# Experts: on GpSimd, the root of a tile before the scatter of an older tile and the gather of a later one

## The chip, the core and the metric

The kernel runs on one core of one Trainium2 chip. The metric is the device time of one execution in microseconds (us); a run gives one such time, and the median of several runs is quoted. The engines are named as in the profile: PE (TensorE, matrix products; PEld is its weight load), DVE (VectorE), ACT (ScalarE), POOL (GpSimd) and SP (SyncE, which only issues DMAs here).

## What is computed

One decoder layer on 8 sequences of 224 tokens, 512 features each: self-attention, cross-attention to a context of 750 positions, and a mixture of experts, each followed by a residual sum and a layer norm. The part that matters here is the mixture. Of its reference:

```
probs = softmax(x_flat @ Wr + br)
topk_w, topk_idx = top_k(probs, 2)          # of 16 experts
h = x_flat @ W1[e] + b1[e]
h = layernorm(h) * g1[e] + be1[e]           # needs 1 / sqrt(var + eps) of each row
h = gelu(h)
expert_out = h @ W2[e] + b2[e]
y = sum over the two chosen experts of weight * expert_out
```

The kernel computes only the two chosen experts of each token.

## The kernel before, in words

The program runs stage after stage: self-attention, cross-attention in two halves, the output projection with the router, then `experts` (which holds `routing`), then `combine`. The change lies in `experts`, from about 2150 us to 2505 us of the profile.

**Tiles.** Each token goes to two experts, so there are 3584 pairs. They are sorted by expert into 43 tiles of 128 rows, each of one expert (`N = SLOT_TILES = 43`). Tiles are taken alternately from the first and the second half of the list (`tile`), so even and odd steps each have their own expert and their own weight buffer, and a buffer is loaded again only when its expert changes: SP issues the load at every step, with a condition that makes it move nothing when the expert is the same.

**One tile's way.** POOL gathers the 128 rows of the tile from DRAM by an indirect DMA (`gather`, L1912; software descriptors, one of four buffers, `AHEAD = 4`). PE transposes them (L2051), ACT (L1955) and DVE (L2007) split them into a high and a low part. PE multiplies with W1 (the first layer, `ex_h`: a bias product at L2036 and twelve products of L89 to L91). DVE takes the moments (L2017, L2022). POOL computes the inverse root of the variance in three small operations: add eps (L82), power (L84), and minus mean times root (L1936); together they are called the root here. ACT norms the tile (L1958). PE transposes the result (L2067), ACT applies the GELU (L1973) and splits it (L1977, DVE's part is L2027). PE multiplies with W2 (the second layer, `ex_y_bank`). ACT copies the result out of PSUM (L1964, one of two buffers), and POOL scatters its rows to DRAM by an indirect DMA (`scatter`, L1921). W2 arrives in full precision and is split per tile by ACT (L1969) and DVE (L2025, 128 x 2048 elements); W1 was split in an earlier stage and arrives in both parts, 2 MB a load (L1870); W2 is 1 MB a load (L1878).

**Order on each engine.** Every engine runs its own program in order, and semaphores join them. At step i:

- PE: transposes of tile i+1, first layer of i, transposes of the normed tile i-1, second layer of i-2.
- ACT: split of i+1, norm of i-1, copy-out of i-3 (which first waits until the scatter of i-5 has landed, since it reuses its buffer), split of W2 for i-1, GELU of i-1 and its split.
- DVE: split of i+1, moments of i, split of W2 for i-1 (L2025), split of the GELU of i-1 (L2027).
- SP: load of W1 for tile i+1, issued when the first layer of i-1 is done (L1870), then gains and biases (L1885) and W2 (L1878) for i-1.
- POOL, written out by hand (L1924 to L1937): scatter of i-3, gather of i+3, root of i. A scatter waits until its tile has been copied out and until the scatter before it has landed (`y_stored`, L1917 on); a gather waits until PE has read the buffer that it fills.

```python
            for i in range(N + 3):
                if i >= 3:
                    scatter(i - 3)
                if i and i + AHEAD - 1 < N:
                    gather(i + AHEAD - 1)
                if i < N:
                    pool.wait_ge(mv_ready, i + 1)
```

Of the kernel before, what the change touches and what calls it, by code (L numbers as in the profile page):

```python
# [78 lines left out]
def pool_inverse_root(pool, y, v, minus_half, eps, done, count, alone):  # L79

    own_instruction(pool, alone)
    pool.tensor_scalar(v, v, eps, 1.0, ALU.add, ALU.mult).then_inc(done, 1)  # L82
    pool.wait_ge(done, count + 1)
    pool.tensor_tensor(y, v, minus_half, ALU.pow).then_inc(done, 1)  # L84
# [9 lines left out]
def own_instruction(eng, counter):  # L94


    eng.sem_inc(counter, 1)
# [1652 lines left out]
def experts(nc, earlier, x2_rows, w1_split, b1, ffn_gb, w2, b2, y_rows):  # L1750
# [11 lines left out]
    N = SLOT_TILES  # L1762
    with ExitStack() as stack:
# [9 lines left out]
        AHEAD = 4  # L1773
# [48 lines left out]
        def tile(u, p, d=0):  # L1822

            return u + (p + d) // 2 + (N + 1) // 2 * ((p + d) % 2)
# [14 lines left out]
        @block.gpsimd  # L1839
        def _(pool):  # L1840

            pool.memset(bias_raw[:], 0.0).then_inc(zeroed, 1)
            make_identity(pool, ident[:], ident_done)
            pool.iota(row_expert[:], pattern=[[0, SLOT]], base=0, channel_multiplier=1,
                      allow_small_or_imprecise_dtypes=True).then_inc(setup_pool, 1)
            pool.memset(minus_half[:], -0.5).then_inc(ident_done, 1)
            pool.wait_ge(ident_done, 3)
# [57 lines left out]
        @block.gpsimd  # L1905
        def _(pool):
            def gather(i):
                pool.wait_ge(codes_ready, 2)
                if i >= AHEAD:
                    pool.wait_ge(xT_full, i - AHEAD + 1)  # L1910
                t = tile(i // 2, i % 2)
                pool.indirect_dma_start(x[i % AHEAD][:], None, x2_rows,  # L1912
                                        bass.IndirectOffsetOnAxis(ap=token_i[:, t:t + 1].bitcast(U32), axis=0))\
                    .then_inc(x_loaded[i % AHEAD], 16)

            def scatter(i):
                pool.wait_ge(y_ready, i + 1)  # L1917
                if i:
                    pool.wait_ge(y_stored[(i - 1) % 2], 16 * ((i - 1) // 2 + 1))
                t = tile(i // 2, i % 2)  # L1920
                pool.indirect_dma_start(y_rows, bass.IndirectOffsetOnAxis(ap=code_i[:, t:t + 1].bitcast(U32), axis=0),  # L1921
                                        y[i % 2][:], None).then_inc(y_stored[i % 2], 16)

            for i in range(AHEAD):  # L1924
                gather(i)
            for i in range(N + 3):
                if i >= 3:
                    scatter(i - 3)
                if i and i + AHEAD - 1 < N:
                    gather(i + AHEAD - 1)  # L1930
                if i < N:
                    pool.wait_ge(mv_ready, i + 1)
                    pool_inverse_root(pool, rs[i % 2][:, 0:1], mv[:, 1:2], minus_half[:], LN_EPS, root_done, i * 2, waits_alone)
                    pool.wait_ge(root_done, i * 2 + 2)
                    own_instruction(pool, waits_alone)
                    pool.tensor_scalar(rs[i % 2][:, 1:2], mv[:, 0:1], rs[i % 2][:, 0:1], -1.0, ALU.mult, ALU.mult)\  # L1936
                        .then_inc(norm_ready, 1)  # L1937
            for p in range(2):
                pool.wait_ge(y_stored[p], 16 * ((N + 1 - p) // 2))

# [282 lines left out]
```

## Time and profile before

| | us |
|---|---|
| median of 3 runs | 2571.32 |
| lowest and highest of them | 2568.0, 2575.32 |
| the profiled execution | 2572.0 |
| its span, first to last instruction | 2570.5 |
| PE busy in the span | 2288.4 (89%) |
| DVE busy | 1438.6 (56%) |
| ACT busy | 1063.5 (41%) |
| POOL busy | 921.2 (36%) |

The profile is of one execution. Times in it are microseconds from the first instruction; L12 is line 12 of the kernel. A row of the timeline gives the start, the duration, the engine, the line, the operation, what it writes and reads, and in brackets how long its engine sat idle before it and what ended that wait. Busy shares are averages over stages with different limits, so the expert stage has to be read by itself. For a DMA that POOL issues, the duration is that of writing its descriptors; the landing is told apart.

### The profile page before, as it was taken

The page shows a single profiled execution, that of the slowest core. Times are in us where ns is not written, and L with a number is a line of the kernel's source. Part 1 is how long each engine was busy: PE and PEld are TensorE (multiplying, and loading weights), DVE is VectorE, ACT ScalarE, POOL GpSimd, SP SyncE. Part 2 cuts the span into 40 slices and gives each one's busy share as a digit, 9 for nine tenths or more (in the row PEclk, how much of TensorE's full clock was granted, in tenths as well). Part 3 has the DMA queues.
Part 4 walks back from the last instruction along what each step waited for, and adds up shares of the span by engine and source line. Part 5 has one row for each costly group of instructions (what it writes and reads, how often), then busy time and mean ns, then how long its engine had stood idle before and what let it go on. Part 6 is the DMA issues. An engine that isn't in the chain of part 4 may idle for free. (4 is left out here: it accounts for less than half of the span.)

```text
span 2570.5 us, 41030 instructions
## 1 busy us (share of the span) xinstructions
PE 2288.4 (89%) x13671; PEld 2060.8 (80%) x13671; DVE 1438.6 (56%) x2760; ACT 1063.5 (41%) x2017; POOL 921.2 (36%) x861
## 2 busy tenths in 40 slices
PE   6999769999999999976999999999996984989980
PEld 5989759899899899865989989989986763767760
DVE  4444347456466466453745745646646666656656
ACT  2111125345355354342634534535534112767761
POOL 4666424134143143222413414414311222555650
PEclk9999889999999999988999999999998986999995
DMA  7777541120120110004112012012001424776437
GB/s 243 242 240 235 196 164 27 44 69 13 56 69 12 57 53 28 22 13 160 27 43 69 21 49 69 12 57 65 16 22 61 141 80 169 282 247 230 153 111 229
DMA packets 138990, 263.29 MB, mean 102 GB/s; under 512 B 16021, under 2 KB 85765, under 8 KB 136741
## 3 DMA queue, kind: packets, MB, share of 16 engines
q1 hardware_dynamic: 118452, 189.05, 23.1%
q0 software_dynamic: 20192, 72.89, 8.2%
q8 instruction: 44, 0.72, 0.1%
q10 hardware_dynamic: 272, 0.39, 0.0%
q14 instruction: 30, 0.24, 0.0%
HBM read 273.17 MB, written 70.91 MB: 134 GB/s over the span
## 5 line engine op out<-in xcount | busy, mean ns | idle before, releaser
L869 POOL TENSOR_SCALAR xa_probs<-xa_probs,xa_stat 112x752 f32<-112x752 f32 x256 | 228.6, 896 | 1040.2 <-DVE xa_stat L1083 1040.2
L89 PE MATMUL xa_ring<-xa_ctx_hi,xa_wk_hi 128*128 128x376 f32 x1024 | 346.3, 338 | 58.0 <-POOL xa_ctx_lo L857 50.3
L90 PE MATMUL xa_ring<-xa_ctx_lo,xa_wk_hi 128*128 128x376 f32 x1024 | 345.1, 337 | 0.0
L91 PE MATMUL xa_ring<-xa_ctx_hi,xa_wk_lo 128*128 128x376 f32 x1024 | 344.6, 337 | 0.0
L952 ACT ACTIVATE xa_probs<-xa_scores,xa_stat 112x752 f32<-112x752 f32 x256 | 227.6, 889 | 210.4 <-DVE xa_stat L1073 202.9
L89 PE MATMUL xa_ring<-xa_wv_hi,xa_ctx_hi 128*128 128x512 f32 (+1 forms) x768 | 303.7, 395 | 4.4 <-DVEq L719 3.4
L91 PE MATMUL xa_ring<-xa_wv_hi,xa_ctx_lo 128*128 128x512 f32 (+1 forms) x768 | 302.5, 394 | 0.0
L90 PE MATMUL xa_ring<-xa_wv_lo,xa_ctx_hi 128*128 128x512 f32 (+1 forms) x768 | 302.2, 394 | 0.0
L1042 DVE TENSOR_TENSOR xa_v<-xa_ring,xa_v 128x512 fp32r<-128x512 f32 x96 | 66.3, 691 | 415.2 <-ACT xa_v L927 402.2
L927 ACT CAST xa_v<-xa_ring 128x512 fp32r<-128x512 f32 x96 | 56.3, 586 | 459.0 <-PE xa_ring L91 369.8
L89 PEld LDWEIGHTS xa_ring<-xa_ctx_hi,xa_wk_hi 128*128 128x128 f32 x1024 | 195.0, 190 | 59.7 <-issue 50.7
L1070 DVE TENSOR_REDUCE xa_stat<-xa_scores 112x1 f32<-112x752 f32 x256 | 238.1, 930 | 0.0
L1058 DVE TENSOR_TENSOR xa_pT_lo<-xa_ring,xa_pT_hi 128x448 fp32r<-128x448 f32 x384 | 216.4, 618 | 20.3 <-ACT xa_pT_hi L940 17.6
L1050 DVE TENSOR_TENSOR xa_k<-xa_ring,xa_k 64x376 fp32r<-64x376 f32 (+1 forms) x256 | 140.1, 547 | 140.1 <-ACT xa_k L934 138.5
L884 POOL TENSOR_TENSOR xa_ctx_lo<-xa_raw,xa_ctx_hi 128x752 fp32r<-128x752 f32 (+1 forms) x112 | 200.8, 1811 | 15.7 <-ACT xa_ctx_hi L958 10.6
L91 PEld LDWEIGHTS xa_ring<-xa_ctx_hi,xa_wk_lo 128*128 128x128 f32 x1024 | 195.1, 190 | 0.0
L90 PEld LDWEIGHTS xa_ring<-xa_ctx_lo,xa_wk_hi 128*128 128x128 f32 x1024 | 195.0, 190 | 0.0
L934 ACT CAST xa_k<-xa_ring 64x376 fp32r<-64x376 f32 (+1 forms) x256 | 119.8, 468 | 165.7 <-PE xa_ring L91 152.1
L1178 PE MATMUL xa_scores<-xa_k,xa_q_hi 128*112 128x376 f32 x512 | 177.7, 347 | 9.8 <-DVE xa_k L1050 9.8
L1201 PE MATMUL xa_ring<-xa_pT_hi,xa_v 128*128 128x224 f32 (+1 forms) x768 | 179.0, 275 | 7.6 <-DVEq L719 6.3
L940 ACT CAST xa_pT_hi<-xa_ring 128x448 fp32r<-128x448 f32 x384 | 181.9, 540 | 8.3 <-PE xa_ring L1189 1.5
L1201 PE MATMUL xa_ring<-xa_pT_lo,xa_v 128*128 128x224 f32 (+1 forms) x768 | 180.2, 277 | 0.0
(273 smaller groups left out, 5314.7 us busy)
## 6 DMA issues: line engine op xcount, KB each, us to landing
ex_w<-w_split_scratch SPq DMA_DIRECT2D x43, 2048.0 KB
ex_w_raw<-in_L_ffn_W_dram SPq DMA_DIRECT2D x43, 1024.0 KB
w_split_scratch<-sa_e_split POOLq DMA_DIRECT2D x32, 1024.0 KB, 5.4
xa_raw<-in_ctxT_dram SPq DMA_DIRECT2D x56, 376.0 KB, 4.8
xa_raw<-in_ctxT_dram SPq DMA_DIRECT2D x56, 374.0 KB, 4.4
sa_e_raw<-in_L_ffn_W_dram POOLq DMA_DIRECT2D x32, 512.0 KB, 6.8
xa_q_raw<-qT_scratch SPq DMA_DIRECT2D x32, 448.0 KB, 5.6
qT_scratch<-sa_xq SPq DMA_DIRECT2D x8, 896.0 KB, 5.2
```

What stands on the lines that cost most here:

```text
L89: pe.matmul(out, stat_hi, mov_hi, start=first, stop=False)
L90: pe.matmul(out, stat_hi, mov_lo, start=False, stop=False)
L91: return pe.matmul(out, stat_lo, mov_hi, start=False, stop=last)
L869: pool.tensor_scalar(probs[:, h % 2, j, 0:KW], probs[:, h % 2, j, 0:KW], stat[:, h, j, 3:4], 1.0, ALU.mult, ALU.mult).then_inc(probs_ready, 1)
L884: pool.tensor_tensor(lo, source, as_f32(hi), ALU.subtract).then_inc(part_lo, 1)
L940: act.copy(pT_hi[:, 2 * n:2 * n + 2, :].rearrange("p t s -> p (t s)"), bank("transposes", h, n)[:, 0:2 * S]).then_inc(ring_first, 1)
L952: act.activation(probs[:, h % 2, j, 0:KW].rearrange("p (i s) -> p i s", i=2), s_bank[j][0:QT, :, 0:HALF], ACT.Exp, bias=stat[:, h, j, 1:2] ...
L1050: ins = dve.tensor_tensor(k[(slice(DH, 128), *part)], bank("keys", pair, n)[i * DH:(i + 1) * DH, 0:width], as_f32(k[(slice(0, DH), *part)] ...
L1058: dve.tensor_tensor(pT_lo[part].rearrange("p t s -> p (t s)"), bank("transposes", h, n)[:, 0:2 * S], as_f32(pT_hi[part]).rearrange("p t s ...
L1070: dve.tensor_reduce(stat[:, h, j, 0:1], s_bank[j][0:QT, :, 0:HALF], mybir.AxisListType.XY, ALU.max)\
L1178: last = pe.matmul(s_bank[j][0:QT, i, 0:HALF], q[:, h, j * QT:(j + 1) * QT], k[:, h % 4, i * HALF:(i + 1) * HALF], start=(n == 0), stop=(n ...
L1201: last = pe.matmul(bank("product", h)[:, 0:S], v[0:rows, t, h].rearrange("p i d -> p (i d)"), p[0:rows, t, :], start=(t == 0 and n == 0), ...
```

## The change

In POOL's loop the root of tile i moves ahead of the scatter of tile i-3 and the gather of tile i+3. The operations, their waits and their buffers stay as they are.

```diff
             for i in range(N + 3):
-                if i >= 3:
-                    scatter(i - 3)
-                if i and i + AHEAD - 1 < N:
-                    gather(i + AHEAD - 1)
                 if i < N:
                     pool.wait_ge(mv_ready, i + 1)
                     pool_inverse_root(pool, rs[i % 2][:, 0:1], mv[:, 1:2], minus_half[:], LN_EPS, root_done, i * 2, waits_alone)
...
                     pool.tensor_scalar(rs[i % 2][:, 1:2], mv[:, 0:1], rs[i % 2][:, 0:1], -1.0, ALU.mult, ALU.mult)\
                         .then_inc(norm_ready, 1)
+                if i >= 3:
+                    scatter(i - 3)
+                if i and i + AHEAD - 1 < N:
+                    gather(i + AHEAD - 1)
             for p in range(2):
```

## Rows read from the trace of the kernel before

**Rows 1.** Busy time by stretch: us, engines (instructions), granted clock, DMA share, GB/s.
```profile
2196.06:2468.24 272.18, 250.15 (x1191) 199.75 (x1190) 167.40 (x246) 198.17 (x319) 160.27 (x176) 0.98 0.61 211
2388.26:2415.98 27.72, 27.72 (x137) 22.43 (x136) 19.06 (x29) 22.41 (x37) 18.72 (x21) 1.00 0.37 121
...
2257.20:2260.50 3.30, 3.30 (x11) 2.62 (x9) 1.48 (x1) 3.27 (x6) 2.42 (x2) 0.50 0.50 167
```

**Rows 2.** Waits, 2185 to 2475 us: us in total, times, longest.
```profile
POOL y_scratch L1921 <- DMA y_scratch<-ex_y,rt_code_i: 46.5, 13, 4.7
...
PE ex_gT L2067 <- ACT ex_normed L1958: 21.9, 13, 3.7
ACT ex_w_hi L1969 <- DMA ex_w_raw<-in_L_ffn_W_dram: 13.6, 5, 5.4
```

**Rows 3.** Timeline, a late scatter on POOL and the wait on PE behind it.
```profile
2250.82 2.14 POOL L1921 DMA_INDIRECT y_scratch<-ex_y,rt_code_i  x1 [4.22 <-DMA y_scratch<-ex_y,rt_code_i]
...
2256.77 0.82 PE L2067 MATMUL ex_gT<-ex_ident,ex_normed 128*128 128x128 f32 x4 [2.02 <-ACT ex_normed L1958]
```

**Rows 4.** Timeline of PE: end of tile 31's first layer, transposes, the last tile.
```profile
2405.36 0.40 PE L91 MATMUL ex_h<-ex_w,ex_xT_lo 128*128 128x512 f32 x1
...
2415.98 0.60 PE L2051 MATMUL ex_xT<-ex_ident,ex_x 128*128 128x128 f32 x4
...
2491.98 0.66 PE L2067 MATMUL ex_gT<-ex_ident,ex_normed 128*128 128x128 f32 x4 [2.38 <-ACT ex_normed L1958]
```

**Rows 5.** Timeline of DVE and POOL at the quiet tile 31.
```profile
2406.68 0.18 DVE L2022 BATCH_NORM_AGGREGATE ex_mv<-ex_bn 128x2 f32<-128x6 f32 x1 [0.19 <-DVE ex_bn L2017]
...
2407.60 0.99 POOL L1912 DMA_INDIRECT ex_x<-x_scratch,rt_token_i  x1 [0.30 <-issue]
...
2411.31 0.27 POOL L1936 TENSOR_SCALAR ex_rs<-ex_mv,ex_rs 128x1 f32<-128x1 f32 x1 [0.21 <-POOL ex_rs L84]
```

**Rows 6.** Timeline of SP: issues of first-layer weights that move data.
```profile
2234.25 0.34 SPq L1870 DMA_DIRECT2D ex_w<-w_split_scratch  x1
...
2265.79 0.34 SPq L1870 DMA_DIRECT2D ex_w<-w_split_scratch  x1
...
2412.97 0.34 SPq L1870 DMA_DIRECT2D ex_w<-w_split_scratch  x1
...
2472.16 0.34 SPq L1870 DMA_DIRECT2D ex_w<-w_split_scratch  x1
```

**Rows 7.** Timeline and instructions: POOL and DVE where the root meets L2025.
```profile
2168.94 1.04 POOL L1912 DMA_INDIRECT ex_x<-x_scratch,rt_token_i  x1 [0.46 <-issue]
...
2179.81 0.18 DVE L2022 BATCH_NORM_AGGREGATE ex_mv<-ex_bn 128x2 f32<-128x6 f32 x1 [0.19 <-DVE ex_bn L2017]
2179.91 2.26 DVE L2025 TENSOR_TENSOR ex_w_lo<-ex_w_raw,ex_w_hi 128x2048 fp32r<-128x2048 f32 x1
...
2180.20 2.02 POOL L82 TENSOR_SCALAR ex_mv<-ex_mv 128x1 f32<-128x1 f32 x1 [5.45 <-DVE ex_mv L2022]
...
2183.40 0.27 POOL L1936 TENSOR_SCALAR ex_rs<-ex_mv,ex_rs 128x1 f32<-128x1 f32 x1 [0.21 <-POOL ex_rs L84]
...
L82 POOL TENSOR_SCALAR ex_mv<-ex_mv x43: 181/672/2024, 2167.2 to 2487.8; 128x1 f32<-128x1 f32 x43
```

**Rows 8.** POOL's DMAs: two scatters, landings (2265, 2233, 2185), all gathers.
```profile
2265.14 1.06 POOL L1921 DMA_INDIRECT y_scratch<-ex_y,rt_code_i  x1 [1.58 <-ACT ex_y L1964]
...
2233.38 1.06 POOL L1921 DMA_INDIRECT y_scratch<-ex_y,rt_code_i  x1 [1.58 <-ACT ex_y L1964]
...
DMA to landing us min/median/max: 8.2/8.2/8.2
...
DMA to landing us min/median/max: 4.7/4.7/4.7
...
DMA to landing us min/median/max: 6.0/6.0/6.0
...
DMA to landing us min/median/max: 3.2/4.7/9.0
```

## The prediction

> **What bounds the kernel now.** I read the busy times by stretch first. Between the transposes of tile 6 (2196.06 us) and tile 41 (2468.24 us) the expert stage spends 272.18 us on 35 tiles, 7.78 us a tile; in a quiet stretch of four tiles PE is busy for all 27.72 us, 6.93 us a tile, at full clock [rows 1]. PE is the bound, and 272.18 - 35 x 6.93 = 29.6 us of the stage is waste. The table of waits says what it is: PE's transposes of the normed tile (L2067) waited 21.9 us in 13 cases for ACT's L1958, and POOL, whose root L1958 needs, had waited 46.5 us for older scatters to land [rows 2]. The timeline shows one case: POOL sat 4.22 us before scatter L1921 at 2250.82, the root stood behind that scatter, and PE idled 2.02 us before L2067 [rows 3]; the clock then stood at half for 3.30 us [rows 1]. Only the longest of the 13, 3.7 us, is not POOL's: ACT waited up to 5.4 us for second-layer weights there (L1969) [rows 2].
>
> I count one quiet tile (31) from the end of its first layer, T = 2405.36 + 0.40 = 2405.76 [rows 4]. Its moments are done at 2406.86 = T + 1.10, POOL's gather starts at 2407.60 = T + 1.84, and the root ends at 2411.57 = T + 5.81 [rows 5]. PE wants the normed tile one tile later, near T + 6.8. SP's next issue of first-layer weights, L1870 at 2412.97, is at T + 7.21 [rows 6]; PE's transposes L2051 of tile 34, for which this round would gather once the change is in, start at 2415.98 = T + 10.22 [rows 4].
>
> **The change, step by step.** Nothing is added or removed: per tile the same three small operations, one scatter and one gather. POOL's order is written by hand, so nothing can put it back. What moves is the phase.
>
> *The root* no longer stands behind a scatter that waits for an older one to land. Gain: 21.9 - 3.7 = 18.2 us of idle PE; one fall of the clock, 3.30 us at half speed, so 1.65 us; and the last tile, where L2067 idled 2.38 us while its root stood behind a scatter [rows 4]. Together 22.2 us. Not all of it is free: ACT's other four waits for second-layer weights come to 13.6 - 5.4 = 8.2 us [rows 2] and lie partly under the late root. Between 0 and 8.2 us of them will now show on PE; I take 5, as the root covers them in most cases. The scatter's own wait costs nothing in its new place as long as it ends before the next tile's moments. Net gain 17.2 us.
>
> *Where the root lands.* DVE starts L2025 about as soon as its moments are done. One early tile shows the root in just this place: moments done at 2179.99, L2025 from 2179.91, L82 at 2180.20 taking 2.02 us where it can take 0.18, and L1936 done at 2183.67, 3.68 us after the moments [rows 7]. So the root ends at T + 1.10 + 3.68 = T + 4.78; without the 1.84 us that L82 stood, it would be T + 2.9. The Trainium skill, page "SBUF — State Buffer", section "SBUF: two separate sides", speaks against the change here: VectorE and GpSimd share a port pair by an exclusive lock, and whoever comes second stands for the whole instruction. The row agrees (2.02 us beside L2025's 2.26). Without such a lock the gather would go out 1.8 us earlier, and the time would be the first rival's.
>
> *The DMAs behind the root.* After L1936 POOL took 0.46 us to its next DMA in the one tile where nothing else held it [rows 7]; a scatter takes 1.06 us and the step to the gather 0.31 us [rows 5, 8]. The gather of tile i+3, today at T + 1.84, starts at T + 4.78 + 0.46 + 1.06 + 0.31 = T + 6.61. The shortest landing is 3.2 us [rows 8], so T + 9.8, still 0.4 us ahead of PE. Who waits for it is L2051, and behind it everything on PE. The scatter, moved to T + 5.24, stays 2 us ahead of SP's issue, and ACT's copy that reuses its buffer comes a tile later: cost nothing, unless its landing takes over 7 us.
>
> *Past SP's queue.* This is where I see the price. Today scatter and gather go out beside the load of an earlier tile and have until T + 10.2 to get past it. In the new order the gather of tile i+3 goes out 0.6 us before SP issues the load of that same tile's weights, and PE wants it only 3 us after that issue. When the load moves data (2 MB), how far ahead must POOL be? A scatter that started 0.65 us before the issue (2265.14 to 2265.79) took 8.2 us to land; one that started 0.87 us before (2233.38 to 2234.25) took 4.7 [rows 6, 8]. At 0.60 I take the side of the nearer row: between its 8.2 and the 9.0 of the longest gather [rows 8], 8.6. For the load at 2412.97 that is 2412.37 + 8.6 = 2421.0, against 2415.98: PE idles 5.0 us. The bounds are 1.1 us (with 4.7) and 5.4 us (with 9.0). After such a gap the clock may fall: nothing, or up to twice the 1.65 us seen after a gap of 2.02; I take the 1.65.
>
> The count: weights go into two buffers in turn, and loads that move data come in runs. A second load of a run is safe, since the stall at the first has pushed it back. Eight loads are exposed. Three come after quiet tiles (2412.97 and 2472.16 are the last two [rows 6]), where the phases above hold: 3 x 6.65 = 20.0 us. Five come in busy stretches (2234.25 and 2265.79 among them), where a late weight shifts L2025 and the root ends anywhere between T + 2.9 and a little over T + 4.8; I take two of the five, 13.3 us, less 3 us of weight waits that such stalls cover: 10.3 us.
>
> **Sum.** 2572.0 (the profiled execution; its span is 2570.5, and the median of the runs, 2571.32, is the same within 0.03%) - 17.2 + 20.0 + 10.3 = 2585.1 us. A measurement of this kernel can tell 0.3%, 7.7 us, from no change.
>
> **The rivals.** *First, faster.* The gather gets out ahead of the loads everywhere. The point of decision is a start about 0.8 us before L1870's issue, between the two rows, so the forecast hangs on 0.2 us: a root done at T + 4.5, or a shorter step than 0.46 us behind it, is enough. For it: the row at 0.87, and that the 0.46 is a single row. Against it: the row at 0.65 and the 2.02 us of L82. Then the net gain is left alone: 2572.0 - 17.2 = 2555 us, between 2550 (weight waits keep nothing of the 22.2) and 2558 (they keep 8.2).
>
> *Second, even.* The gather is caught in part only: it lands after 4.7 to 6.0 us, as did the other scatter that started some 0.9 us ahead [rows 8], and PE idles 1.1 to 2.4 us at each of eight loads with no fall of the clock, 9 to 19 us: 2564 to 2574 us. The Trainium skill, page "DMA: Bandwidth & Descriptors", section "Queues, rings and completion order", has a DMA engine take turns between its queues, one packet of descriptors after another; with short turns this rival would be the rule, at 2564 to 2574 us. The trace leans against short turns: a scatter issued 0.65 us ahead took 8.2 us.
>
> *Third, slower by another way.* Even in quiet tiles the gather has 0.4 us to spare; if the root ends 0.6 us later than in the one row, each of some 20 quiet tiles waits 0.2 us for L2051, 4 us on top of the forecast: 2589 us.
>
> **How the numbers follow.** Forecast, the gather caught at the quiet loads and at some others: 0.48. First rival 0.28, second 0.20, third 0.04. The forecast's own range runs from three stalls alone (2572 - 17 + 20 = 2575) to all eight at 5.4 + 1.65 us (2572 - 17 + 56 = 2611). With a tenth left out at each end the range is 2553 to 2604. Slower by over 0.3% (above 2579): 0.43 from the forecast, 0.04 from the third rival, 0.02 from the second, 0.49. Faster (below 2563.6): 0.26 from the first, 0.04 from the second, 0.30. The rest, 0.21, is within 0.3%.
>
> **What would show it.** In the profile of the changed kernel POOL's waits for a scatter's landing before L1921 should all but vanish, L82 should mean over 1.5 us, and L1936 should end near T + 4.8. L2067's idle time should fall from 21.9 us to a few, and in its place L2051 should show 20 to 40 us of waiting for the gather, in gaps of about 5 us that begin some 3 us after an L1870 that moves data, the load now at 2412.97 among them. I am wrong if L2051 has no such waits, or if gathers that start 0.6 us ahead of L1870 land in under 5 us.

## The result, and the profile after

| | median, us | lowest to highest | runs |
|---|---|---|---|
| before, same comparison | 2568.69 | 2563.67 to 2575.32 | 6 |
| changed | 2588.72 | 2578.97 to 2594.91 | 6 |

The ratio is 1.0071, with a 95% interval of 1.0055 to 1.0088: the change costs about 18 us (0.0071 x 2569). The profiled execution of the changed kernel took 2578.97 us (span 2577.4), the fastest of its six, and 7.0 us more than the profiled execution of before (2572.0). What follows explains these 7 us from the trace; the other five took 3.0 to 15.9 us longer, and there is no trace of them. The mean granted clock on record goes from 0.948 in the shortest of the six to 0.943 in the longest, which over 2590 us is up to 13 us of PE's time (an estimate from these numbers); what made the clock fall more often is not shown.

Busy time by stretch of the changed kernel comes first: stretch in us and its length, busy us and instructions of PE, PEld, DVE, ACT and POOL, granted clock, DMA share, GB/s.
```profile
2196.03:2465.69 269.66, 249.97 (x1191) 200.03 (x1191) 166.74 (x247) 197.36 (x318) 166.11 (x176) 0.98 0.60 213
2465.69:2509.37 43.68, 31.64 (x129) 24.56 (x127) 17.13 (x23) 22.66 (x36) 20.11 (x20) 0.85 0.33 121
2332.30:2339.10 6.80, 5.30 (x15) 4.34 (x16) 0.89 (x2) 3.54 (x4) 0.00 (x0) 0.50 0.25 83
2475.70:2482.50 6.80, 5.29 (x15) 4.32 (x16) 0.89 (x2) 3.54 (x4) 0.00 (x0) 0.50 0.30 114
```
The first stretch answers to the 272.18 us of [rows 1], tile 6 to tile 41: it is 2.52 us shorter. The second is the end of the stage, from tile 41's transposes to the landing of the last scatter. Before, it was:
```profile
2468.24:2504.28 36.04, 29.23 (x129) 22.64 (x127) 18.29 (x24) 23.35 (x38) 16.60 (x18) 0.93 0.40 139
```
It has grown by 7.64 us. Take PE's busy time from the lengths: in both stretches together PE idled 22.03 + 6.81 = 28.84 us before and 19.69 + 12.04 = 31.73 after. Its busy time went from 279.38 to 281.61 us for the same 1320 matmuls. So the change made 2.9 us of idle PE and 2.2 us of slower PE. The last two lines of the first fence show where PE was slow: the granted clock is 0.50 (the 1.2 GHz level) for 6.80 us, from the last 1.5 us of each of the two longest stalls on.

The waits of the changed kernel, 2185 to 2490 us (us in total, times, longest), against [rows 2]:
```profile
ACT ex_w_hi L1969 <- DMA ex_w_raw<-in_L_ffn_W_dram: 33.4, 13, 7.4
...
PE ex_xT L2051 <- DMA ex_x<-x_scratch,rt_token_i: 23.7, 11, 5.7
...
POOL y_scratch L1921 <- DMA y_scratch<-ex_y,rt_code_i: 8.6, 5, 3.3
...
PE ex_gT L2067 <- ACT ex_normed L1958: 0.4, 1, 0.4
```
The change does what it says. POOL's wait for older scatters falls from 46.5 to 8.6 us, and PE's wait for the normed tile from 21.9 to 0.4. But PE now waits 23.7 us for gathers at L2051, and ACT's wait for second-layer weights has grown from 13.6 to 33.4 us. One bill was paid with another of the same size. ([rows 2] ends at 2475 us; up to there the changed kernel has the same 8.6, 0.4 and 33.4 us. With the end of the stage, 2185 to 2515 us, PE's wait for the normed tile is 24.9 us before and 2.4 after.) ACT's longer wait shows hardly anywhere on PE: from 2185 to 2515 us PE waits for the gathers and the normed tile alone, 23.7 and 2.4 us.

The longest of the new gaps, on three engines. POOL at tile 20, whose round gathers for tile 23 (start, us, engine and line, idle before in brackets):
```profile
2319.00 2.03 POOL L82 TENSOR_SCALAR ex_mv<-ex_mv 128x1 f32<-128x1 f32 x1 [0.55 <-DVE ex_mv L2022]
2321.12 0.90 POOL L84 TENSOR_TENSOR ex_rs<-ex_mv,ex_minus_half 128x1 f32<-128x1 f32 x1
2322.23 0.26 POOL L1932 TENSOR_SCALAR ex_rs<-ex_mv,ex_rs 128x1 f32<-128x1 f32 x1 [0.21 <-POOL ex_rs L84]
2323.28 1.06 POOL L1921 DMA_INDIRECT y_scratch<-ex_y,rt_code_i  x1 [0.79 <-issue]
2324.65 1.00 POOL L1912 DMA_INDIRECT ex_x<-x_scratch,rt_token_i  x1 [0.30 <-issue]
```
SP's next load of first-layer weights, which moves data, and PE at tile 23:
```profile
2324.94 0.35 SPq L1870 DMA_DIRECT2D ex_w<-w_split_scratch  x1
...
2333.80 1.12 PE L2051 MATMUL ex_xT<-ex_ident,ex_x 128*128 128x128 f32 x4 [5.70 <-DMA ex_x<-x_scratch,rt_token_i]
```
The gather starts 0.29 us ahead of the 2 MB load and lands 9.1 us later; PE stands for 5.70 us, and its transposes then run at half clock (1.12 us where they take 0.60 in [rows 4]). The lead of a gather over the load of its own tile decides. At the load that stood at 2412.97 before, POOL, SP and PE show a lead of 2412.55 - 2411.70 = 0.85 us and a gap of 0.69:
```profile
2411.70 1.00 POOL L1912 DMA_INDIRECT ex_x<-x_scratch,rt_token_i  x1 [0.30 <-issue]
...
2412.55 0.34 SPq L1870 DMA_DIRECT2D ex_w<-w_split_scratch  x1
...
2416.42 0.66 PE L2051 MATMUL ex_xT<-ex_ident,ex_x 128*128 128x128 f32 x4 [0.69 <-DMA ex_x<-x_scratch,rt_token_i]
```
And at the last load, for tile 42, a lead of 0.54 us and a gap of 4.43:
```profile
2469.07 1.00 POOL L1912 DMA_INDIRECT ex_x<-x_scratch,rt_token_i  x1 [0.30 <-issue]
...
2469.61 0.34 SPq L1870 DMA_DIRECT2D ex_w<-w_split_scratch  x1
...
2477.21 1.11 PE L2051 MATMUL ex_xT<-ex_ident,ex_x 128*128 128x128 f32 x4 [4.43 <-DMA ex_x<-x_scratch,rt_token_i]
```
This gap, with the 2.4 us by which PE's work in the last stretch got slower (29.23 to 31.64 us), is most of the 7.64 us by which the end of the stage grew. Another 1.8 us lies behind PE's last instruction (its end: 2500.48 before, 2503.78 after). The scatter of tile 39 now stands behind the root of the last tile, and each of the three scatters after it waits 2.5 us for the one ahead to land. The last scatter before, and then, of the changed kernel, the scatter of tile 39 and the last one:
```profile
2501.57 0.96 POOL L1921 DMA_INDIRECT y_scratch<-ex_y,rt_code_i  x1 [2.50 <-ACT ex_y L1964]
```
```profile
2494.84 1.04 POOL L1921 DMA_INDIRECT y_scratch<-ex_y,rt_code_i  x1 [0.41 <-issue]
...
2506.65 0.97 POOL L1921 DMA_INDIRECT y_scratch<-ex_y,rt_code_i  x1 [2.49 <-DMA y_scratch<-ex_y,rt_code_i]
```
From PE's last instruction to the last landing it was 3.8 us and is 5.6. The 2.9 us of idle PE are, to 0.1 us, these 1.8, plus the 23.7 us at L2051, less the 22.5 by which L2067 fell.

Not every gap is of this kind. Tile 8 is the second of a run of loads that move data:
```profile
2200.02 0.34 SPq L1870 DMA_DIRECT2D ex_w<-w_split_scratch  x1
...
2206.35 1.00 POOL L1912 DMA_INDIRECT ex_x<-x_scratch,rt_token_i  x1 [0.30 <-issue]
...
2208.01 0.34 SPq L1870 DMA_DIRECT2D ex_w<-w_split_scratch  x1
...
2214.48 0.66 PE L2051 MATMUL ex_xT<-ex_ident,ex_x 128*128 128x128 f32 x4 [3.30 <-DMA ex_x<-x_scratch,rt_token_i]
```
Its gather is 1.66 us ahead of its own load and still takes 8.1 us to land: it goes out 6.3 us behind the load of tile 7 (and 3.4 us behind that round's second-layer weights). There are five gaps behind a load, before tiles 8, 12, 16, 18 and 28 (3.30, 1.98, 1.55, 2.82 and 1.54 us), 11.2 us together; tile 18 has no load of its own that moves data, it follows the last load of a run. The gathers of tiles 12, 16 and 28 go out 4.2 us behind the load ahead; those of tiles 8 and 18 go out 6.3 us behind it, but only 3.4 and 3.7 us behind second-layer weights. Where no second-layer weights came in between, a gather 6.2 to 6.5 us behind a load was not caught: those of tiles 9, 13, 17, 24, 29 and 35 land after 3.8 to 4.8 us, and PE does not wait. The gaps with short leads, before tiles 7, 23, 34 and 42 (0.85, 5.70, 0.69 and 4.43 us), come to 11.7.

### The profile page after: what moved, and what is told of

It is laid out like the page before. It is cut to its first block and busy times, and to the rows that moved or that the text cites. A ratio compares the mean times of both kernels' runs of the same rounds, so it can differ in the third digit from the quotient of the medians.

```text
span 2577.4 us, 41030 instructions
## 1 busy us (share of the span) xinstructions
PE 2288.9 (89%) x13671; PEld 2060.9 (80%) x13671; DVE 1439.5 (56%) x2760; ACT 1062.7 (41%) x2017; POOL 929.3 (36%) x861
## 5 line engine op out<-in xcount | busy, mean ns | idle before, releaser
L884 POOL TENSOR_TENSOR xa_ctx_lo<-xa_raw,xa_ctx_hi 128x752 fp32r<-128x752 f32 (+1 forms) x112 | 200.4, 1804 | 15.9 <-ACT xa_ctx_hi L958 10.8
```

The source lines that it names most:

```text
L884: pool.tensor_tensor(lo, source, as_f32(hi), ALU.subtract).then_inc(part_lo, 1)
```

## The experiments

My theory: the loss is the gather's, sent out by the late root within a fraction of a microsecond of a weight load; without the loads nothing is lost, and the further the gather is ahead of the load, the less. Rivals: the loss comes from the root's slower step itself (2 us of L82 beside L2025), or from ACT's longer waits for second-layer weights.

**e1: gather ahead of the scatter.** Root first as in the change, then the gather, then the scatter.
```diff
-                if i >= 3:
-                    scatter(i - 3)
                 if i and i + AHEAD - 1 < N:
                     gather(i + AHEAD - 1)
+                if i >= 3:
+                    scatter(i - 3)
```


> The changed order with scatter and gather swapped: root, gather, scatter. Theory (the gather goes out too late and lands behind the load of weights): the gather starts some 1.4 us earlier, about 2 us ahead of L1870's issue, so PE's 24 us of waiting for gathers in L2051 fall under 6 us and the kernel is 10 to 20 us faster than before the change, 25 to 35 us faster than the changed one. Rival (the cost is the root's meeting with DVE's L2025, or the later scatter): nothing of that moves, the time stays within 8 us of the changed kernel, about 2580 to 2595.

Measured: 2567.35 us, ratio to before 0.9981 [0.9968, 0.9995], so some 23 us under the changed kernel by the ratios. The gathers at quiet loads lead by 1.7 to 2.0 us, land in 3.4 to 3.5, and PE does not wait for them. In the waits, 2185 to 2490 us:
```profile
ACT ex_y L1964 <- DMA y_scratch<-ex_y,rt_code_i: 18.9, 11, 3.3
...
PE ex_gT L2067 <- ACT ex_normed L1958: 10.9, 7, 4.2
...
PE ex_xT L2051 <- DMA ex_x<-x_scratch,rt_token_i: 4.6, 4, 2.5
```
L2051 falls from 23.7 to 4.6 us. The gain over before is smaller than I expected: now ACT waits for scatters (L1964, 18.9 us), and the normed tile waits 10.9 us at L2067. The longest of these seven waits, 4.2 us, has another cause: it follows ACT's longest wait for second-layer weights, 6.6 us.

**e2: gather, root, scatter.** The gather goes to the head of the round, so each tile's gather goes out behind the root and scatter of one round earlier than in the changed kernel.
```diff
             for i in range(N + 3):
+                if i and i + AHEAD - 1 < N:
+                    gather(i + AHEAD - 1)
                 if i < N:
                     pool.wait_ge(mv_ready, i + 1)
...
-                if i and i + AHEAD - 1 < N:
-                    gather(i + AHEAD - 1)
```


> Gather of tile i+3 first, then the root of i, then the scatter of i-3: only the scatter moves behind the root, the gather keeps the tile it had. Theory: the gather has almost a whole tile (some 7 us) more, so L2051 waits under 3 us in all; POOL's root no longer stands behind the wait for a landing; 12 to 22 us faster than before, 2547 to 2557. Rival (the scatter behind the root is what costs, by ACT's copy that waits for its landing): no faster than before, and ACT's L1964 shows waits for landings of 10 us or more.

Measured: 2560.22 us, ratio 0.9962 [0.9947, 0.9976], about 10 us faster than before where I expected 12 to 22. PE has no wait for a gather any more. L2067 still waits 15.6 us in 6 cases, and the two longest of them (6.0 and 5.1 us) have another cause than before. ACT and PE in the second longest case:
```profile
2208.85 1.90 ACT L1969 CAST ex_w_hi<-ex_w_raw 128x2048 fp32r<-128x2048 f32 x1 [7.65 <-DMA ex_w_raw<-in_L_ffn_W_dram]
...
2213.19 0.78 ACT L1958 ACTIVATE ex_normed<-ex_h,ex_rs 128x512 f32<-128x512 f32 x1
...
2214.03 1.11 PE L2067 MATMUL ex_gT<-ex_ident,ex_normed 128*128 128x128 f32 x4 [5.10 <-ACT ex_normed L1958]
```
ACT stood 7.65 us for second-layer weights, and L1958 was queued behind it. That is a second, separate loss, which e6 takes up.

**e3 and e4: no weight loads.** Both leave out the loads of weights, in the changed order (e3) and in before's (e4): `changed` is always 0, so all tiles are computed with the first expert's weights.
```diff
-... tensor_tensor(changed[:, 1:], expert_f[:, 1:], expert_f[:, 0:N - 1], ALU.not_equal)
+... tensor_tensor(changed[:, 1:], expert_f[:, 1:], expert_f[:, 1:], ALU.not_equal)
```


> The changed kernel with the conditional loads of weights left out after the first of each buffer: every tile is computed with the first expert's weights of its half. Theory: without loads nothing stands ahead of a gather, L2051 waits under 3 us, the clock does not fall inside the stage, and the time equals that of the order of before with the loads left out, within 8 us (about 2535 to 2550). Rival (the order itself costs, by the lock between L2025 and the root or by the scatter): still 10 us or more slower than the order of before with the loads left out.

> The kernel before with the conditional loads of weights left out after the first of each buffer: every tile is computed with the first expert's weights of its half. Theory: scatters land in about 3 us everywhere, POOL's waits for landings (46.5 us) vanish, L2067 waits under 3 us, 25 to 32 us less than before, 2536 to 2545. Rival (the late root has another cause than the loads): L2067 still waits 10 us or more.

Measured: e3 2541.04 us, 0.9879 [0.986, 0.9898]; e4 2538.76 us, 0.9875 [0.9857, 0.9894]. The intervals are on top of each other: without loads the order makes no difference that can be told. The root's slow step is there in e3 as nowhere else; POOL's L82, 2150 to 2520 us, of e3 and after it of the changed kernel (count, busy us and mean ns, idle us and what ended it):
```profile
L82 POOL TENSOR_SCALAR ex_mv<-ex_mv 128x1 f32<-128x1 f32 x43 | 80.1, 1863 | 41.7 <-DVE ex_mv L2022 41.7
```
```profile
L82 POOL TENSOR_SCALAR ex_mv<-ex_mv 128x1 f32<-128x1 f32 x43 | 43.8, 1018 | 90.1 <-DVE ex_mv L2022 90.1
```
And yet PE waits for gathers in e3 hardly at all:
```profile
PE ex_xT L2051 <- DMA ex_x<-x_scratch,rt_token_i: 0.5, 2, 0.3
```
The gathers start as late as in the changed kernel (T + 6.6, at tile 23 T + 6.95 and 0.29 us ahead of SP's issue), and that of tile 23 lands in 3.4 us; the issue behind it moves nothing. So the first rival falls: a slow root costs nothing by itself. It is the gather beside a load that costs. These two runs leave out the second-layer weights as well, so they do not part the gather from ACT's waits for those; PE's own waits do, as no wait of PE follows from ACT's 33.4 us but 0.4 us at L2067, and so does e1, which is 23 us under the changed kernel while ACT still waits 20.8 us. The gain of the change hangs on the loads too: in e4 the scatters land in time, and L2067 waits 2.1 us in all.

**e5: SP waits for the moments.** The changed kernel with the first-layer load held back until the moments of the tile that frees the buffer are done, about 1.1 us.
```diff
                     sp.wait_ge(h_full, i - 1)
+                    sp.wait_ge(mv_ready, i - 1)
```


> The changed kernel; SP issues the first-layer weights L1870 only after the moments of the tile that frees the buffer, some 1.1 us later than now. POOL is left alone. Theory (what decides is how far the gather is ahead of L1870): the gather starts about 1.7 us ahead of the issue and not 0.6 us, so PE's 24 us of waiting for gathers in L2051 fall under 8 us, and the kernel is 8 to 20 us faster than the changed one (2569 to 2581), although a load has 1 us less. Rival (the gather is late because POOL is late, whatever SP does): L2051 waits 18 us or more and the time is that of the changed kernel or above.

Measured: 2580.8 us, ratio 1.0036 [1.0023, 1.0048], 9 us under the changed kernel by the ratios. The gathers at quiet loads now lead by 1.4 to 2.5 us, land in 3.4 to 3.9, and no gap there is over 0.46 us. The gaps in the busy runs stay, up to 3.93 us:
```profile
ACT ex_w_hi L1970 <- DMA ex_w_raw<-in_L_ffn_W_dram: 42.4, 13, 8.4
...
PE ex_xT L2052 <- DMA ex_x<-x_scratch,rt_token_i: 20.8, 16, 3.9
```
(L2052 and L1970 are L2051 and L1969, one line further down.) So half of the loss, by the ratios, goes with a longer lead over a tile's own load. My expectation for L2051, under 8 us, was missed: its 20.8 us are what the rival said, though the time is not. The gaps behind an earlier load aren't cured by this, and with the later load ACT waits longer (42.4 us against 33.4).

**e7: the root out of L2025's way.** DVE waits for the root before it starts L2025.
```diff
                 if real(j):
+                    if real(i):
+                        dve.wait_ge(norm_ready, i + 1)
                     dve.wait_ge(w2_hi_done, j + 1)
```


> The changed kernel; DVE starts L2025 only after the root of the tile just measured, so that the two cannot meet. Theory (L82 stands for L2025 and that makes the gather late): L82 takes about 0.2 us, the root ends near T + 2.6 and the gather starts near T + 4.5, some 2.7 us ahead of L1870; L2051 waits under 8 us, and the time is 10 to 25 us under the changed kernel, 2564 to 2578. Rival (the lock is of no account, the gather would be caught anyway): L2051 waits 18 us or more, 2580 to 2595.

Measured: 2569.21 us, ratio 0.9997 [0.9983, 1.0011], 19 us under the changed kernel by the ratios. L82 takes 0.18 to 0.19 us in all 43 cases, and the root ends at T + 2.6. I expected the gather 2 us earlier for it; it came 0.44 us earlier, at T + 6.19. DVE and POOL of e7 at tile 20 show why (L2027 is here what was L2025):
```profile
2327.50 2.29 DVE L2027 TENSOR_TENSOR ex_w_lo<-ex_w_raw,ex_w_hi 128x2048 fp32r<-128x2048 f32 x1 [1.55 <-POOL ex_rs L1932]
```
```profile
2328.25 2.48 POOL L1921 DMA_INDIRECT y_scratch<-ex_y,rt_code_i  x1 [0.79 <-issue]
2331.03 1.00 POOL L1912 DMA_INDIRECT ex_x<-x_scratch,rt_token_i  x1 [0.30 <-issue]
```
The scatter now runs beside L2025 and takes 2.48 us instead of 1.06: the stall has moved one step on. At the quiet loads the earlier gather suffices: the gathers lead by 1.03 to 1.14 us where they led by 0.29 to 0.85, land in 3.4 to 4.3, and the gaps there are gone (0.11 us at most). The large gaps left, 1.6 to 6.6 us, are in the busy runs, and they keep L2051 high:
```profile
PE ex_xT L2053 <- DMA ex_x<-x_scratch,rt_token_i: 19.0, 8, 6.6
```
(L2053 is L2051.) So the time came out as my theory had it, and the wait as the rival had it: I expected under 8 us.

**e6 and e8: second-layer weights first.** e6 is e2, e8 is before, each with SP's round turned: the loads of gains and second-layer weights go ahead of the first-layer load.
```diff
-                if real(i + 1) and not known_below(i + 1, 2):
-                    load_w1(u, p, 1, expert_of(u, p, 1))
                 if real(i - 1) and not known_below(i - 1, 2):
                     ...
                     load_w2(u, p, -1, e)
+                if real(i + 1) and not known_below(i + 1, 2):
+                    load_w1(u, p, 1, expert_of(u, p, 1))
```


> Gather, root, scatter on POOL, and in SP's round the gains and the second-layer weights before the first-layer weights, so that L1878 goes out as soon as its buffer is free, some 6 us earlier, and L1870 still when the first layer is done. Theory (what is left in the gather-first order, two gaps of 5.1 and 6.0 us in L2067, is ACT waiting for second-layer weights that stand behind a first-layer load): ACT's waits in L1969 fall from 24.7 us under 8 us and the time goes to 2542 to 2552. Rival (the loads are bound by the bandwidth there, whatever the order): L1969 still waits 18 us or more, 2555 to 2562.

> The order of before on POOL with SP's round turned round as in the run beside it (second-layer weights first). It tells what that part is worth by itself. Theory: before, the late root hides most of ACT's waits for weights, so only the one gap of 3.7 us with its fall of the clock goes: 0 to 10 us faster than before. Rival (the weights are the bound in both orders): as fast as the gather-first order with the same change, within 5 us.

Measured: e6 2549.39 us, ratio 0.9911 [0.9894, 0.9927], the fastest of all that keep the loads, about 23 us under before and 41 us under the changed kernel by the ratios. e8 2565.56 us, ratio 0.9976 [0.9964, 0.9989]. The waits of e6:
```profile
ACT ex_w_hi L1969 <- DMA ex_w_raw<-in_L_ffn_W_dram: 6.4, 5, 1.7
PE ex_gT L2067 <- ACT ex_normed L1958: 5.6, 3, 2.6
```
ACT's wait falls from e2's 24.7 to 6.4 us and L2067's from 15.6 to 5.6. In e8 ACT's wait for these weights is gone as well, yet L2067 keeps 16.5 us of the 24.9 that it has before with the last tile counted, as POOL still waits 51.1 us for scatters. Root ahead of scatter, with the gather left early (e2), gains 0.4%; weights in the other order (e8) gain 0.2%; both together (e6) gain 0.9%. That is more than the sum of the two, by about as much as the three intervals leave open.

## Why the prediction was right, and where it was not

The forecast, 2585.1 us, stands 3.6 us under the median. As a change it was 13.1 us, against some 18 by the ratio and 7.0 between the two profiled executions. The side and the mechanism held: the gather behind the root is caught by the weight load, and PE stands at L2051. Point by point:

- **The root's gain.** Forecast 18.2 us less at L2067 in the stage; measured 21.9 - 0.4 = 21.5. Of ACT's four other waits I let 5 us show on PE. They grew, L1969 by 19.8 us, but at most 0.4 us of them became a wait of PE: this term of the sum was too large. The 2.38 us of the last tile were not gained. L2067 idles 2.02 us there, though its root stands behind no scatter any more: POOL's second operation (L84, at 2491.38) took 2.55 us beside DVE.
- **The scatter's new place.** I put its cost at nothing. That holds until the stage ends; there the last scatters, late and each waiting for the one ahead to land, cost 1.8 us.
- **The root's place.** Forecast end T + 4.78 and gather start T + 6.61; at quiet tiles the trace has T + 4.78 and T + 6.63 with L82 at 2.03. The row of one early tile [rows 7] carried this. The Trainium skill, "SBUF — State Buffer", section "SBUF: two separate sides", gives a reason, an exclusive lock on a port pair that VectorE and GpSimd share. e7 agrees as to L82: kept clear of L2025, it takes 0.19 us. My expectation that L82 would mean over 1.5 us was wrong: it means 1.02. In busy stretches L2025 itself is late, so that the root gets by it.
- **The price of a load.** Forecast: a lead of 0.60 us, landing after 8.6 us, 5.0 us of gap, deciding point at about 0.8 us. Measured in quiet stretches, lead to landing: 0.29 to 9.1, 0.54 to 8.1, 0.85 to 4.7 us. The point of decision lies between 0.54 and 0.81 (tile 7's lead, which landed after 4.8). The weakest number of the forecast was rightly named, but one constant stood for a step: the quiet load at 2412 (lead 0.85) cost 0.69 us where I had 6.65, and tile 23's cost 5.70 and a longer fall of the clock. The leads of the four short cases run from 0.29 to 0.85 us, on both sides of the step. That the changed kernel's times spread over 16 us might come from this; it is argued, and there is no trace of a longer one.
- **The count, the step that failed.** "A second load of a run is safe, since the stall at the first has pushed it back." At four of the five second loads it is the other way round. At the first loads of the busy runs (tiles 11, 15, 27) the root met no L2025, the gather led by 2.8 us, and PE did not wait; the second tiles' gathers (8, 12, 16, 28), sent out behind the first load, landed after 7.4 to 8.1 us and made gaps of 1.54 to 3.30. Only at tile 24, behind the stall of 5.70 us, did the sentence hold. e5 shows it apart from the lead: there tile 8's gather was 1.79 us ahead of its own load and took 7.7 us, where 1.42 us sufficed at tile 23 (3.9 us).
- **The sum came out by offsets, so its nearness is in part luck.** I had five stalls of 5.0 us, 25 us; the trace has 23.7 us in 11 cases, only two of them near 5. Put together, my terms for idle PE make 25 - 3 - 18.2 - 2.38 + 5 = 6.4 us and those for the clock 5 x 1.65 - 1.65 = 6.6, against the profiled execution of before. The trace has 2.9 and 2.2 us of these, and another 1.8 us between the last scatter's landing and the end of the span (66.2 us before, 68.0 after). In this execution the clock was the term that I had too large: the gap of 3.30 us at tile 8, for one, was followed by transposes at their full-clock 0.66 us. Whether it was too large for the median is open.
- **The rivals.** The first (the gather gets ahead) holds where the lead is over 0.8 us, and e1, e2 and e7 make it hold at every quiet load. The second, with short turns, would be a landing of 4.7 to 6.0 us at every load. Two of the four short leads did land so (4.7 and 4.8), the two others took 8.1 and 9.1. So the rule of the Trainium skill's "DMA: Bandwidth & Descriptors", section "Queues, rings and completion order", that an engine takes turns by packets, does not by itself give the landing here. The third (quiet tiles without a load wait 0.2 us each) did not happen, as its condition, a root 0.6 us later than the row, did not come: the quiet root ends at T + 4.78, and in e3, with the roots there too, L2051 waits 0.5 us in all.

## What to carry to other kernels

When a small step is moved ahead of DMA issues on the same queue, look at what the issues run into at their new place: here 0.3 us more of lead over a 2 MB load on another queue made the difference between a landing of 8 us and one of 5. Keep the transfer that PE wants next at the head of its engine's round, and let the one that is wanted latest go last (e2). Look at the end of the loop too: there the late scatters cost 1.8 us. A late root and late weights were two limits, and curing either one gave less than half of what both gave (e2 and e8 against e6).

## What the runs showed of the hardware that was not expected

A gather that goes out 4.2 us behind the issue of a 2 MB load can still be caught, though it is 2.7 us ahead of the next load: 7.4 to 7.8 us to land at tiles 12, 16 and 28, against 3.2 to 4.0 us without loads (e3). At 6.2 to 6.5 us behind it lands after 3.8 to 4.8, unless second-layer weights were issued in between (8.1 and 6.7 us, tiles 8 and 18). So both loads can hold it; how much of the first group is the next load's was not told apart.

Keeping one POOL operation clear of a long DVE one does not free POOL. In e7 the root lost its 2 us of standing, and the scatter behind it took 2.48 us instead of 1.06. The trace of before had a case already: the scatter at 2250.82 that took 2.14 us [rows 3], also beside L2025. Of the 2.17 us that the root gained (T + 4.79 to T + 2.62), the gather kept 0.44.
